# First layer: a round's chain beside its neighbours' attentions, values mixed in head pairs

## The diff under test

The rounds cross. A slot n holds the first attention of round n (part X) and the second attention of round n-1 (part Y). Beside part X stand the chain of round n-1 from the layer up to the second attention's keys, the tail of round n-2 and the norms of the head of round n+1; beside part Y stand the chain of round n up to the layer up, and the queries, keys and values of round n+1. Slots run from -1 to 9, so slots 1 to 7 have both attentions. Each piece is put beside a step by its number. The chain's products go through one bank (`psS[3]`), with `psG` for the queries and heads. The dummy multiplications are gone. The gelu is one instruction over 2016 columns after four copies out of the bank; the squares move from VectorE to GpSimd, as do the second scalings of the norms; ScalarE takes all copies of turned probabilities, of which VectorE had every other one in the second attention. Values are mixed for two heads at a time, alternating between the heads by half of the keys. The last mixing and the last sums of an attention run within the next attention. Several buffers are doubled or moved, and semaphores are shared with later phases.

The core of the diff (GpSimd's squares; ScalarE's copies and its side of the chain; TensorE's mixing, chain and slots):

```diff
+    DOWN, SQUARES, HIDDEN, CHAIN_FM, CHAIN_Q = 10, 13, 16, 21, 24
+    HEAD_T, HEAD_FM = 16, 22
+
+
+    DIFFERENCE, PROJECTED, HEAD_V, UP_FM = 4, 6, 9, 12
+
+
+    first_start = lambda r: 48 * r - 16 if r else 0
+    second_start = lambda r: 48 * r + 64 if r < ROUNDS - 1 else 48 * r + 32
+    FIRST = {first_start(r): r for r in range(ROUNDS)}
+    SECOND = {second_start(r): r for r in range(ROUNDS)}
+    exists = lambda r: 0 <= r < ROUNDS
+    SLOTS = range(-1, ROUNDS + 2)
...
+        def squares(i):
+
+            hold(pool, gelu_out, "B", i, 1)
+            for c in (0, 2):
+                g.tensor_tensor(raw[:, c:c + 2, :], big[:, c:c + 2, :], big[:, c:c + 2, :], ALU.mult).then_inc(up_sq.sem, 1)
+            hold(pool, up_sq, "B", i, 2)
+            g.tensor_tensor(raw[:, 0:2, :], raw[:, 0:2, :], raw[:, 2:4, :], ALU.add).then_inc(up_sq.sem, 1)
+            hold(pool, up_sq, "B", i, 3)
+            g.tensor_tensor(raw[:, 0, :], raw[:, 0, :], raw[:, 1, :], ALU.add).then_inc(up_sq.sem, 1)
+
...
-                if m >= 1 and ((m - 1) % 2 == 1 or phase == "D" or off == 0):
+                if m >= 1:
...
+        def chain_after_up(i, m):
+
+            if m in (1, 3, 5, 7):
+                c = m // 2
                 hold(act, up_psum, "B", i, c + 1)
...
+                a.activation(raw[:, c, :], psS[3][:, 0:PAIR], ACT.Identity, bias=colc["L0_attn_mb1"][:, c:c + 1]).then_inc(up_act.sem, 1)
+            if m == 7:
+                hold(act, up_act, "B", i, NC_F)
+                a.activation(flat_big, flat_raw, ACT.Gelu).then_inc(gelu_out.sem, 1)
+            if m == DOWN + 1:
+                hold(act, down_psum, "B", i, 1)
+                a.copy(dn[:, 0:2, :], psS[3][0:TOK, 0:2 * (D + 1)].rearrange("p (t d) -> p t d", t=2)).then_inc(down_out.sem, 1)
+            if m == SQUARES + 1:
+                hold(act, down_psum, "B", i, 2)
+                a.copy(dn[:, 2:4, :], psS[3][0:TOK, 0:2 * (D + 1)].rearrange("p (t d) -> p t d", t=2))
+                a.copy(sqm[:, :], psS[3][0:TOK, 2 * (D + 1):2 * (D + 1) + TILES]).then_inc(down_out.sem, 1)
+            if m == CHAIN_FM + 1:
+                feature_major("B", i, 2, colv["L0_ffn_ln1_g"], colv["L0_ffn_ln1_b"], dst=xTc, ps=psS[3])
+            if m - CHAIN_Q - 1 in range(8):
+                group, p = divmod(m - CHAIN_Q - 1, 2)
+                if group == 0 and exists(i + 1):
+                    hold(act, (qs_ready, k_ready)[p], "B", i + 1, 4)
...
+            def mix_two(m):
+
+                for k in (m, m + 1):
+                    out_, before_ = taken(phase, off, k)
+                    hold(pe, out_, phase, i, before_ + 1)
+                if m % 4 == 0 and (m >= 4 or off):
+                    hold(pe, sums_out, phase, i, (off + m) // 4)
+                if m == 0:
+                    hold_values()
+                for c in range(2):
+                    for k in (m, m + 1):
+                        b, n = k // H, k % H
+                        j = 32 * (n % 4)
+                        last = mmul(psO[j:j + vd + 1, 0:SEQ], v_of(2 * b + c, n // heads_a_value), probT[k % 2][:, c * SEQ:(c + 1) * SEQ],
+                                    start=c == 0, stop=c == 1)
+                        if c == 1:
+                            last.then_inc(mixed.sem, 1)
...
-        def round_of_b(i, first, final):
-            hold(pe, qs_ready, "B", i, 4)
-            hold(pe, k_ready, "B", i, 4)
-            hold(pe, v_ready, "B", i, 1)
-            warm(psS[3], WARM_START)
-            if not first:
-                hold(pe, normed, "B", i - 1, HEADS_B // 4)
-            attention("B", i, 0, H0, HD0, VD0, qs0, ks0, lambda t, n: v17[:, t, n, :], False, H0 // V0,
-                      None if first else lambda m: tail_of_round(i - 1, m))
-            warm(psS[3], WARM_DIFFERENCE)
-            hold(pe, diff_out, "B", i, 1)
-            turn_to_features("B", i, n_)
-            warm(psS[3], WARM_TURN)
-            hold(pe, fm_ready, "B", i, 2)
-            out_projection(psS[0], wo0, proj_psum)
-            warm(psS[3], WARM_NORMS)
-            hold(pe, ln_out, "B", i, 3)
-            turn_to_features("B", i, n_)
-            warm(psS[3], WARM_TURN)
-            hold(pe, fm_ready, "B", i, 3)
-            for c in range(NC_F):
-                mmul(psS[c][:, 0:PAIR], w1m[:, c * P:(c + 1) * P], xT[:, :], start=True, stop=True).then_inc(up_psum.sem, 1)
-            if not final:
-                before_head(i + 1)
-            hold(pe, up_act, "B", i, NC_F)
-            for t in range(TILES):
-                at = (t % 2) * (D + 2)
-                for c in range(NC_F):
-                    mmul(psT[t // 2][0:TOK, at:at + D + 1], big[:, c, tile(t)], w2m[:, c, :], start=c == 0, stop=c == NC_F - 1)
-            hold(pe, chain, "B", i, SQUARED)
-            for t in range(TILES):
-                at = (t % 2) * (D + 2)
-                last = mmul(psT[t // 2][0:TOK, at + D + 1:at + D + 2], sq[:, 0, tile(t)], frac[:, 0:1], start=True, stop=True)
-            last.then_inc(down_psum.sem, 1)
-            warm(psG, WARM_AGAIN)
-            hold(pe, again_out, "B", i, 2)
-            turn_to_features("B", i, n_)
-            warm(psT[1], WARM_TURN)
-            hold(pe, fm_ready, "B", i, 4)
-            v_small("B", i, 2, wv1)
-            for group in range(4):
-                if group >= 2:
-                    hold(pe, qs_ready, "B", i, 4 + group - 1)
-                    hold(pe, k_ready, "B", i, 4 + group - 1)
-                mmul(psS[2 * (group % 2)][:, 0:PAIR], wq1[:, group, :], xT[:, :], start=True, stop=True).then_inc(q_psum.sem, 1)
-                mmul(psS[2 * (group % 2) + 1][:, 0:PAIR], wk1[:, group, :], xT[:, :], start=True, stop=True).then_inc(k_psum.sem, 1)
-            warm(psT[1], WARM_SPLIT)
-            hold(pe, qs_ready, "B", i, 8)
-            hold(pe, k_ready, "B", i, 8)
-            hold(pe, v_ready, "B", i, 2)
-            attention("B", i, 2 * H0, H1, HD1, HD1, qs1, ks1, lambda t, n: v17m[:, t, n, :], False, 1,
-                      None if final else lambda m: head_of_round(i + 1, m))
+        def chain_before_up(i, m):
+
+            if m == DIFFERENCE:
+                hold(pe, diff_out, "B", i, 1)
+                if exists(i - 1):
+                    hold(pe, k1_ready, "B", i - 1, 4)
+                turn_to_features("B", i, nd_, ps=psS[3])
+            if m == PROJECTED:
+                hold(pe, fm_ready, "B", i, 1)
+                out_projection(psS[3], wo0, proj_psum, xTc)
+            if m == UP_FM:
+                hold(pe, ln_out, "B", i, 2)
+                if exists(i + 1):
+                    hold(pe, v_ready, "B", i + 1, 1)
+                turn_to_features("B", i, n_, ps=psS[3])
+
...
+        def chain_after_up(i, m):
+
+            if m in (0, 2, 4, 6):
+                c = m // 2
+                if c == 0:
+                    hold(pe, fm_ready, "B", i, 2)
+                else:
+                    hold(pe, up_act, "B", i, c)
+                mmul(psS[3][:, 0:PAIR], w1m[:, c * P:(c + 1) * P], xTc[:, :], start=True, stop=True).then_inc(up_psum.sem, 1)
+            if m == DOWN or m == SQUARES:
+                if m == DOWN:
+                    hold(pe, gelu_out, "B", i, 1)
+                else:
+                    hold(pe, down_out, "B", i, 1)
+                for t in ((0, 1) if m == DOWN else (2, 3)):
+                    at = (t % 2) * (D + 1)
+                    for c in range(NC_F):
+                        last = mmul(psS[3][0:TOK, at:at + D + 1], big[:, c, tile(t)], w2m[:, c, :], start=c == 0, stop=c == NC_F - 1)
+                if m == SQUARES:
+                    hold(pe, up_sq, "B", i, 4)
+                    for t in range(TILES):
+                        at = 2 * (D + 1) + t
+                        last = mmul(psS[3][0:TOK, at:at + 1], raw[:, 0, tile(t)], frac[:, 0:1], start=True, stop=True)
+                last.then_inc(down_psum.sem, 1)
+            if m == CHAIN_FM:
+                hold(pe, down_out, "B", i, 2)
+                hold(pe, again_out, "B", i, 1)
+                turn_to_features("B", i, n_, ps=psS[3])
+            if m == CHAIN_FM + 2:
+                hold(pe, fm_ready, "B", i, 3)
+                v_small(v1_psum, i, xTc, psS[3], wv1)
+            if m - CHAIN_Q in range(8):
+                group, p = divmod(m - CHAIN_Q, 2)
+                if p == 0:
+                    if group:
+                        hold(pe, qs1_ready, "B", i, group)
+                    elif exists(i + 2):
+                        hold(pe, hd_fm_ready, "B", i + 2, 1)
+                    elif exists(i - 1):
+                        hold(pe, slots_ready, "B", i - 1, 1)
+                    mmul(psG[:, 0:PAIR], wq1[:, group, :], xTc[:, :], start=True, stop=True).then_inc(q1_psum.sem, 1)
+                else:
+                    if group:
+                        hold(pe, k1_ready, "B", i, group)
+                    else:
+                        hold(pe, v1_ready, "B", i, 1)
```

(204 more changed lines are left out.)

489 lines of the change are left out of this document (242 added, 247 removed).

## The computation

```python
# per sequence, after the token embedding and its batch norm
x_res = layernorm(h); xn = layernorm(x_res, n1_w, n1_b)
q, k, v = heads(xn @ Wq.T), heads(xn @ Wk.T), heads(xn @ Wv.T)  # 16 score heads, 8 value heads
attn = softmax(q * HD ** -0.5 @ k.T)
out = rmsnorm((attn[:, :, 0] - lam * attn[:, :, 1]) @ v, subln_w) * (1 - LAMBDA_INIT)
h1 = layernorm(out @ Wo.T, n2_w, n2_b) + x_res
z = gelu(layernorm(h1, mln1_w, mln1_b) @ mW1.T + mb1)            # 128 -> 512 wide
h = h + layernorm(z, mln2_w, mln2_b) @ mW2.T + mb2 + h1
x1 = layernorm(layernorm(h), ln1_g, ln1_b)                       # second attention, 8 heads
x = layernorm(h) + softmax(q2 @ k2.T) @ v2 @ wo
x2 = layernorm(x, ln2_g, ln2_b)                                  # routed to 64 experts, top 2
```

## Where the time went without the edit

| what | value |
|---|---|
| time, median of 3 | 2796.99 us |
| profiled execution: time, span | 2782.38 us, 2780.6 us |
| granted TensorE clock, mean | 0.929 of full speed |
| busy TensorE, VectorE, ScalarE, GpSimd | 88%, 45%, 43%, 28% |
| chain of waits, by engine | TensorE 72%, VectorE 7%, GpSimd 5% |
| chain of waits, mixing of values (line 1908), turning (line 1895) | 14%, 11% |

### Its profile

One profiled execution on the slowest core, in us unless ns is written; L12 is line 12 of the kernel. 1 busy time (PEld: TensorE's weight loads), 2 busy tenths in 40 slices (PEclk: granted clock), 3 DMA queues, 4 the chain that ended last, 5 costly groups with the idle time before them and its releaser, 6 DMA issues.

```text
span 2780.6 us, 42285 instructions
## 1 busy us (share of the span) xinstructions
PE 2440.7 (88%) x14639; PEld 1758.8 (63%) x14639; DVE 1262.2 (45%) x3754; ACT 1185.7 (43%) x3056; POOL 770.7 (28%) x936
## 2 busy tenths in 40 slices
PE   3798999999899998999985999968999999998682
PEld 3456565565655556555563888846888888887572
DVE  2445555555455555455543111113545444554554
ACT  0163544546355463554622333314554454554341
POOL 0001020210302012020211111135555466454473
PEclk9898999999999899999986999977999999998897
DMA  6484000000000000000001455520000000000575
GB/s 193 148 332 151 1 9 1 8 1 1 7 1 7 1 2 5 1 5 1 5 1 42 148 160 160 163 88 8 9 14 10 10 16 16 9 9 9 157 218 154
DMA packets 110996, 158.43 MB, mean 57 GB/s; under 512 B 24583, under 2 KB 72764, under 8 KB 105366
## 3 DMA queue, kind: packets, MB, share of 16 engines
q1 hardware_dynamic: 94978, 131.89, 15.2%
q0 software_dynamic: 15808, 23.83, 2.8%
HBM read 90.03 MB, written 71.85 MB: 58 GB/s over the span
## 4 chain that ended last, share of the span: by engine, by line
PE 72%; DVE 7%; POOL 5%; SPq 5%; DMA 4%; issue 4%; ACT 2%; DVEq 0%; POOLq 0%
PE psO L1908 14%; PE psT L1895 11%; PE psS L1875 6%; PE psS L1878 5%; PE psO L1918 5%; PE psS L2100 4%; PE psT L2111 3%; DMA arena<-in_L_ffn_b 2%; POOL ln_r L755 1%; PE psT L1926 1%; PE psS L2145 1%; PE psS L2148 1%; PE psS L2035 1%; PE psG L1856 1%; PE psG L1979 1%
## 5 line engine op out<-in xcount | busy, mean ns | idle before, releaser
L1008 ACT ACTIVATE prob<-psS,nmax 126x252 f32<-126x252 f32 (+1 forms) x1280 | 508.3, 456 | 138.7 <-DVE nmax L1345 68.1
L1021 ACT COPY probT<-psT 126x252 f32<-126x252 f32 (+1 forms) x832 | 322.9, 422 | 437.5 <-PE psT L1895 435.3
L1895 PE MATMUL psT<-ident,prob 126*126 126x126 f32 x2304 | 387.5, 288 | 30.9 <-DVE o_all L1364 17.9
L1347 DVE TENSOR_REDUCE nmax<-psS 126x2 f32<-126x504 f32 x384 | 259.2, 680 | 295.5 <-PE psS L1878 292.5
L1895 PEld LDWEIGHTS psT<-ident,prob 126*126 126x126 f32 x2304 | 249.5, 145 | 113.3 <-issue 30.7
L1908 PE MATMUL psO<-probT,v 126*17 126x252 f32 x1024 | 260.1, 379 | 0.0
L1878 PEld LDWEIGHTS psS<-ks,qs 24*126 24x126 f32 (+1 forms) x768 | 110.6, 189 | 148.0 <-issue 136.7
L1918 PE MATMUL psO<-arena,probT 126*126 126x33 f32 x1536 | 195.7, 265 | 0.3
L1918 PEld LDWEIGHTS psO<-arena,probT 126*126 126x126 f32 x1536 | 193.6, 194 | 1.2 <-ACT probT L1021 1.1
L753 POOL TENSOR_TENSOR ln_e<-ln_mv,eps_t 126x4 f32<-126x4 f32 x48 | 9.7, 201 | 654.4 <-DVE ln_mv L1292 648.8
L1344 DVE TENSOR_REDUCE nmax<-psS 126x1 f32<-126x126 f32 x256 | 73.6, 287 | 254.1 <-PE psS L1881 252.1
(11 more groups left out here) (387 smaller groups left out, 4331.8 us busy)
## 6 DMA issues: line engine op xcount, KB each, us to landing
slot<-arena SPq DMA_DIRECT2D x34, 1023.8 KB
arena<-in_L_ffn_w SPq DMA_DIRECT2D x128, 256.0 KB
arena<-both_w SPq DMA_DIRECT2D x78, 256.0 KB
slot_x<-arena SPq DMA_DIRECT2D x8, 1008.0 KB
arena<-slot_x SPq DMA_DIRECT2D x64, 126.0 KB
slot_y<-arena POOLq DMA_DIRECT2D x64, 126.0 KB, 3.8
arena<-slot SPq DMA_DIRECT2D x78, 65.0 KB
both_w<-in_L_ffn_w SPq DMA_DIRECT2D x2, 2048.0 KB
```

Source lines behind the costliest of these rows:

```text
L1008: last = a.activation(prob[m % 2][:, t, 0:keys], psS[m % S_RING][0:TOK, t * 256:t * 256 + keys], ACT.Exp, bias=nmax[:, m % 4, t:t + 1])
L1021: return nc.scalar.copy(dst, src) if eng is act else nc.vector.tensor_copy(dst, src)
L1347: v.tensor_reduce(nmax[:, m % 4, :], s[0:TOK, :].rearrange("p (t k) -> p t k", t=2)[:, :, 0:SEQ], AX.X, ALU.max, negate=True).then_inc(max ...
L1895: last = nc.tensor.transpose(psT[m % 2][0:TOK, c * SEQ + t * TOK:c * SEQ + (t + 1) * TOK], prob[m % 2][:, t, c * TOK:(c + 1) * TOK], ident ...
```

## Measured

New time over old: 0.9125, so faster.

The kernel after takes 2545.99 us, the median of 4 runs (2534.15 to 2561.11), against 2794.09 us for the kernel before in the same comparison: a ratio of 0.9125, 95% interval 0.9051 to 0.9199, or 248 us less. The prediction said 2590 us and a range of 2460 to 2680.

What follows compares the result with a forecast made beforehand. TensorE was taken to set the pace, by its work in the attentions and its waits in the chain. Seven full slots saving 30 us each: 2797 - 210 = 2590 us, range 2460 to 2680 us.

Steps and rivals of the forecast that it cites:

- the pairs as an extra: Mixing in attention: if two heads' column groups overlapped, 24 pairs would save 20 us a slot; chance four in ten.
- the chain's waits: TensorE's waiting for other engines in the chain between attentions, 26 us a round, before the change mostly filled by dummy multiplications.
- the 164 us: One first-layer round before the change: 44.5 + 73.0 us of attention and 46.5 us of chain.
- the 30 us forecast: Saving in each full slot: 134 us in place of a 164 us round, over seven full slots.
- The price in the prediction: Mixing of values: overlap of two heads saves up to 0.85 us a pair, 20 us a slot of 24 pairs.
- the sum of a slot: A full slot: 44.5 + 73.0 + 20 = about 138 us, plus 6 us stalls less the weighed overlap, given as 134 us.
- the ends: First round's way up and last round's way down stay bare, as one chain did before, so they were said to cancel.
- the chain's real work: TensorE's work in the chain without dummies: layer up and down, queries, keys, turns, projection and values, 20 us a round.
- stalls: Waits of in-order TensorE in a slot, from ScalarE's added copies and GpSimd's squares: 6 us a slot allowed.
- The squares: Squares moved to GpSimd: at 923 ns for 252 columns, about 13 us for 3,528 columns, against some five steps of room.
- The strongest way to slower: Chain's 26 us of waits all repaid inside attentions, squares add 13: slot 177 us, kernel 2890 us; slower given 0.05.

## Looking back

### Why the prediction came out right, and where its steps did not

**The main cause is the mixing in pairs, not the crossing.** The forecast was 2590 us, with most of the gain from putting the chain beside the attentions and the pairs as an extra with a chance of four in ten. Measured one part at a time, pairs alone, with every round left as it was, took the kernel from 2786.9 to 2614.3 us (173 us less), and crossing alone, with one head mixed at a time, from 2781.6 to 2678.0 us (104 us less). Both together take 248 us off: on top of the crossing the pairs are worth some 132 us (2678.0 to 2546.0), on top of the pairs the crossing some 68 us (2614.3 to 2546.0). Crossing here is all the rest of the change, the dummies gone, the squares on GpSimd and the copies on ScalarE included; these were not measured apart. The direction and the range held because the sum gave the overlap a weight and the chain's waits a fair price; the order of the two parts was wrong. That the number came close is in part luck: it is a weighted middle between two outcomes, and the kernel takes 2678 us without the pairs and 2546 us with them. The prediction's own terms also give 138 + 6 - 0.4 x 20 = 136 us a slot, not 134, and so 2601 us. And the 164 us that it took for a round before were those of a quick round; the mean was 168.5 us, which is 4.5 of the 7.7 us by which the saving in a slot came out above the 30 us forecast.

**Two heads overlap on TensorE because they use different column groups.** The prediction read a row of eight products in 1.71 us as two heads back to back with no overlap, and noted that the second head was only just ready. That remark was right. The timeline of the kernel before, at the same eight products, shows it: the second head's weights were loaded only when its probabilities had been copied, 0.73 us after the pair's first product:

```profile
638.72 1.76 PE L1908 MATMUL psO<-probT,v17m 126*17 126x252 f32 x8
...
639.45 0.54 PEld L1908 LDWEIGHTS psO<-probT,v17m 126*17 126x17 f32 x4 [0.20 <-ACT probT L1021]
```

So the row showed a wait and could not show an overlap. With both heads ready, eight products took 0.96 us, as long as one head's four. Mixing head after head in place of alternating left it at 0.97 us and the kernel at 2535.1 us; writing both heads to the same 32 rows, and so to the same column group, made it 1.80 us and the kernel 2641.1 us. So 106 us of what the pairs bring are the overlap itself. (The same rows are also the same addresses; but in the kernel before, products over all 128 columns that wrote to different banks followed one another at 0.85 us each, without overlap.) The price in the prediction, up to 0.85 us a pair and 20 us a round, was right: pairs alone took a round from 168.5 to 148.2 us. The Trainium skill, TensorEngine Tiling (Array Packing), Key Properties, has the rule: "Different tiles can execute LdWeights and Matmul in parallel". This trace agrees, with 0.97 against 1.80 us. That the order within the pair does not matter was seen here, not there.

**Crossing: the sum of a slot was right, the ends were not.** The prediction put the attentions at 117.5 us, the chain's real work at 20 and stalls at 6, some 144 us without overlap. With crossing alone a slot took 145.5 us on average. But it let the ends cancel, since one chain stood bare before as well. Seven slots saved 7 x 23.0 = 161 us and the kernel only 104 (95 in the profiled execution): what lies ahead of and behind the slots costs some 57 to 67 us more than before. That is the step of the sum that failed outright, and it is why crossing brings less than pairs though a slot saves about as much by either. Part of it is the bare way up and down; but 23 us are in the very first attention, which has as good as nothing beside it in either kernel and now takes 91.9 us at a granted clock of 0.72 in place of 69.0 us at 1.00. With crossing and pairs together the ends cost only 16 us: pairs alone take some 28 us off the ends, and the clock of that first attention is 0.83.

**What the two parts give together is less than their sum.** Per round they save 20.3 and 23.0 us alone, 43.3 in sum, and 37.7 us together. On top of the crossing, pairs bring 14.7 us in a slot (145.5 to 130.8), not 20. The shorter TensorE work uncovers waits for ScalarE and VectorE: TensorE stands 4.7 us for the exponential behind the gelu with its two table loads, and 3.7 us for VectorE somewhat later, and the granted clock is at the lower of its two levels behind both. Over the seven slots the granted clock is 0.96 with crossing alone and 0.90 with both. The clock by itself is worth up to 10 us of a slot: two slots of the kernel after in which TensorE stands still equally long, 14.3 us, take 128.6 us at a granted clock of 0.92 and 138.7 us at 0.85. Two attempts at the first of these waits, taking the table loads away (2532.8 us) and filling it with dummy products (2544.4 us), brought no gain that is clear of the spread. The trace of the second shows a reason: four VectorE operations that had run under the gelu met GpSimd's squares and took 5.69 us together (median 1397 ns each over the run, 342 ns in the kernel after), and TensorE waited there instead. The Trainium skill, SBUF — State Buffer, "Who interferes with whom", says that a VectorE instruction with two inputs in SBUF contends with a GpSimd instruction that reads SBUF. These operations are of that kind, and the trace agrees.

**The squares were mis-sized.** 13 us were taken from a GpSimd operation with a scalar per partition at 923 ns for 252 columns; as tensor operations they took 3.69 + 2.32 + 1.25 = 7.3 us. TensorE did not wait for them in the slot looked at; their cost, where they have one, is what they do to VectorE.

**The strongest way to slower** (all of the chain's waits paid again inside the attentions, 2890 us) did not come: even with one head mixed at a time a slot stayed 23 us under a round.

What stays open is what a slot would take with its waits gone: TensorE stands still 15 us of a mean slot of 130.8 us, and how far the clock would rise without these waits was not shown. Moving VectorE's tail operations out of the way of the squares and filling both waits at once was not tried.

### What to carry to other kernels

Before putting a whole chain of hand-overs beside other work, look for products with few output rows: when two of them write to different column groups and are issued in a row, the second was free here (0.96 us for both, 0.95 for one). Weigh what a software pipeline lays bare at its first and last turn against the number of turns: with eight rounds the ends took over a third of what the slots saved by crossing. A row of the profile in which the second of two operations was still waiting for its data says nothing about whether the two can overlap.

### What the runs showed of the hardware beyond expectation

- The two heads of a pair overlap whether their products alternate or follow each other by head: 0.96 and 0.97 us for eight, with 0.95 us for four alone and 1.80 us for eight in one column group.
- A wait that was filled moved the fall of the clock instead of ending it: granted 0.50 at 401.7 to 408.7 us in the kernel after, and, with dummies in that wait, 0.50 at 402 to 406 us, behind the next wait.
- VectorE operations of 342 ns with two inputs in SBUF took up to 2475 ns (median 1397) beside GpSimd's tensor operations of 1.85 us each (3.69 us for two).
